# Query and key stacks filled by three transfers each, with channels ordered (dim, head)

### What is the reference?

```python
# x (4, 512, 256) float32; 16 heads of 16 channels; 8 experts, the top 2 for each token, F = 512
mod = (silu(c) @ wmod).reshape(4, 6, 1, -1)
sa, ca, ga, sb, cb, gb = (mod[:, i] for i in range(6))
ga = (2 * (ga >= 0) - 1) * maximum(abs(ga), 0.25)      # gb likewise
h = layernorm(x) * (1 + ca) + sa
q, k, v = ((h @ W.T).reshape(B, T, 16, 16).transpose(0, 2, 1, 3) for W in (Wq, Wk, Wv))
att = q @ k.T / sqrt(16), causally masked
x = x + ga * (softmax(att) @ v, heads merged) @ Wo.T
h = layernorm(x) * (1 + cb) + sb
probs = softmax(h @ gate_w); the two largest weigh their experts
y = sum over chosen e of p_e * ((silu(h @ w1[e]) * (h @ w3[e])) @ w2[e])
x = x + gb * y
```

### Which lines change?

The channels of a projected unit are ordered (dim, head) instead of (head, dim). For this the rows of wq and wk are loaded to another buffer and turned once by ScalarE, in two activations. split_dram holds a unit's parts as [part, dim, head, token], so that a partition stores three separate pieces of 1 KB instead of one of 3 KB, and a stack's row (one part, one dim, 8 heads) reads 8 KB that lie together instead of eight pieces of 1 KB. The parts of k are stored in the order low, middle, high. Each stack is then filled by three transfers instead of six: three parts to the even rows 0 to 94, two to the odd rows 1 to 63, one to the odd rows 65 to 95. The pairs of parts in the sum are the same six, in another order of rows. The matmuls, the evacuations and the list of steps are as before.

```diff
--- before.py
+++ after.py
@@ -29,8 +29,11 @@
 NTERMS = 6
 KS = NTERMS * HD
 KB = KS + 3
-Q_PART = (0, 0, 0, 1, 1, 2)
-K_PART = (0, 1, 2, 0, 1, 0)
+
+
+
+PART_AT = ((0, 1, 2), (2, 1, 0))
+RUNS = ((3, (0, 0), slice(0, KS, 2)), (2, (0, 1), slice(1, 64, 2)), (1, (0, 2), slice(65, KS, 2)))
 STACKS = 3
 
 
@@ -230,7 +233,7 @@
             return ctx.enter_context(nc.semaphore(name))
 
 
-        split_dram = nc.dram_tensor("split_dram", [UNITS, 2, P, 3, T], BF16)
+        split_dram = nc.dram_tensor("split_dram", [UNITS, 2, 3, HD, HU, T], BF16)
         max_dram = nc.dram_tensor("max_dram", [UNITS, HU, 3, T], BF16)
         mod_dram = nc.dram_tensor("mod_dram", [B, 5 * D], F32)
         gb_dram = nc.dram_tensor("gb_dram", [B, D], F32)
@@ -275,6 +278,7 @@
             at += HG * w
 
         wmod_sb = probs_all[:, 0:DK * 6 * D].rearrange("p (j n) -> p j n", j=DK)
+        wqk_rows = z_all[0][:, 0:2 * DK * D].rearrange("p (w j n) -> p w j n", w=2, j=DK)
         mod_rows = probs_all[0:B, DK * 6 * D:DK * 6 * D + 6 * D]
 
         xg = [z_all[0][:, i * ROW:(i + 1) * ROW] for i in range(XG_RING)]
@@ -361,6 +365,8 @@
         small_loaded = sem("small_loaded")
         wmod_loaded = [sem(f"wmod_loaded{n}") for n in range(3)]
         attn_w_loaded = sem("attn_w_loaded")
+        qk_loaded = sem("qk_loaded")
+        qk_turned = sem("qk_turned")
         first_w_loaded = sem("first_w_loaded")
         last_w_loaded = sem("last_w_loaded")
         pool_const = sem("pool_const")
@@ -475,7 +481,7 @@
             wmod_cols = wmod.rearrange("(j p) n -> p j n", p=P)
             sp.dma_start(wmod_sb[:, :, 0:512], wmod_cols[:, :, 0:512]).then_inc(wmod_loaded[0], 16)
             for n, w in enumerate((wq, wk)):
-                sp.dma_start(wqk_sb[:, n], w.rearrange("(j p) n -> p j n", p=P)).then_inc(attn_w_loaded, 16)
+                sp.dma_start(wqk_rows[:, n], w.rearrange("(j p) n -> p j n", p=P)).then_inc(qk_loaded, 16)
             sp.dma_start(wv_sb, wv.rearrange("(j p) n -> p j n", p=P)).then_inc(attn_w_loaded, 16)
             sp.dma_start(wo_sb[:, :, :], wo.rearrange("(j p) n -> p j n", p=P)).then_inc(attn_w_loaded, 16)
             sp.dma_start(gate_sb[:, :, :], gate_w.rearrange("(j p) n -> p j n", p=P)).then_inc(attn_w_loaded, 16)
@@ -548,7 +554,8 @@
                     _, u, w = key
 
                     sp.wait_ge(low_ready, 2 * u + w + 1)
-                    sp.dma_start(split_dram[u, w], parts[w]).then_inc(parts_stored[w], 16)
+                    sp.dma_start(split_dram[u, w].rearrange("a d h t -> (d h) a t"),
+                                 parts[w]).then_inc(parts_stored[w], 16)
                     if w == 1:
 
                         for v in range(2):
@@ -557,10 +564,10 @@
 
                                 sp.wait_ge(st_filled, 2 * SLOTS * (u - STACKS + 1))
                             stack = (q_stack, k_stack)[v][u % STACKS]
-                            for g in range(NTERMS):
-                                part = (Q_PART, K_PART)[v][g]
-                                src = split_dram[u, v, :, part, :].rearrange("(h d) t -> d h t", d=HD)
-                                sp.dma_start(stack[g * HD:(g + 1) * HD, :, :], src).then_inc(stack_loaded[u % STACKS], 16)
+                            for n, first, rows in RUNS:
+                                src = split_dram[u, v, first[v]:first[v] + n]
+                                sp.dma_start(stack[rows, :, :],
+                                             src.rearrange("a d h t -> (a d) h t")).then_inc(stack_loaded[u % STACKS], 16)
                     if early < EARLY and u == 1 and w == 1:
                         load_weights(early, first_w_loaded)
                         early += 1
@@ -697,7 +704,7 @@
                     _, u, w = key
                     n = 2 * u + w
                     pool.wait_ge(mid_ready, n + 1)
-                    pool.tensor_tensor(parts[w][:, 2, :], rest[w], parts[w][:, 1, :], ALU.subtract).then_inc(low_ready, 1)
+                    pool.tensor_tensor(parts[w][:, PART_AT[w][2], :], rest[w], parts[w][:, PART_AT[w][1], :], ALU.subtract).then_inc(low_ready, 1)
                 elif kind == "constants":
                     (early_constants, late_constants)[key[1]]()
                 elif kind == "max_split":
@@ -710,7 +717,7 @@
                     b = key[1] // TT
                     if b == 0:
                         pool.wait_ge(mods_loaded, 32)
-                        pool.wait_ge(attn_w_loaded, 80)
+                        pool.wait_ge(attn_w_loaded, 48)
                     else:
                         wait_filled(pool, ("out_rows", b * TT - 1))
                     pool.tensor_tensor(wog[:, :, :], wo_sb[:, :, :],
@@ -755,6 +762,12 @@
             act.wait_ge(setup_dve, 1)
             act.activation(c_exp[:, :, :], c_cols[:, :, :], ACT.Exp, scale=-1.0).then_inc(c_step, 1)
 
+            act.wait_ge(qk_loaded, 32)
+            for n in range(2):
+                act.activation(wqk_sb[:, n].rearrange("p j (a d h) -> p (j a) d h", a=2, d=HD),
+                               wqk_rows[:, n].rearrange("p j (a h d) -> p (j a) d h", a=2, d=HD),
+                               ACT.Copy).then_inc(qk_turned, 1)
+
             def silu(k):
                 act.wait_ge(gate_mm, k + 1)
                 act.activation(silu_sb, mx[0][:, :], ACT.Silu).then_inc(silu_done, 1)
@@ -779,12 +792,12 @@
                     wait_filled(act, key)
                     if u >= 1:
                         act.wait_ge(parts_stored[w], 16 * u)
-                    act.activation(parts[w][:, 0, :], misc[:, :], ACT.Copy,
+                    act.activation(parts[w][:, PART_AT[w][0], :], misc[:, :], ACT.Copy,
                                    scale=(HD ** -0.5, 1.0)[w]).then_inc(high_ready, 1)
                 elif kind == "split":
                     _, u, w = key
                     wait_evacuated(act, ("project", u, w))
-                    act.activation(parts[w][:, 1, :], rest[w], ACT.Copy).then_inc(mid_ready, 1)
+                    act.activation(parts[w][:, PART_AT[w][1], :], rest[w], ACT.Copy).then_inc(mid_ready, 1)
                 elif kind == "max_rows":
                     u = key[1]
                     wait_filled(act, key)
@@ -875,7 +888,8 @@
             ins.then_inc(setup_mm, 1)
 
             pe.wait_ge(setup_dve, 4)
-            pe.wait_ge(attn_w_loaded, 80)
+            pe.wait_ge(attn_w_loaded, 48)
+            pe.wait_ge(qk_turned, 2)
 
 
             def expert_of(k):
@@ -957,7 +971,7 @@
                         pe.wait_ge(pool_const, CAUSAL_MADE)
                         pe.wait_ge(mod_ready, 1)
                     if n == 0:
-                        pe.wait_ge(stack_loaded[u % STACKS], 16 * 2 * NTERMS * stack_turn(u))
+                        pe.wait_ge(stack_loaded[u % STACKS], 16 * 2 * len(RUNS) * stack_turn(u))
                     if f >= 2:
                         pe.wait_ge(mx_drained, f - 1)
                     bank = mx[f % 2]
@@ -1279,7 +1293,7 @@
                     if n >= 2:
                         dve.wait_ge(low_ready, n - 1)
                     dve.scalar_tensor_tensor(out=rest[w], in0=misc[:, :], scalar=(HD ** -0.5, 1.0)[w],
-                                             in1=parts[w][:, 0, :], op0=ALU.mult, op1=ALU.subtract).then_inc(dve_evac, 1)
+                                             in1=parts[w][:, PART_AT[w][0], :], op0=ALU.mult, op1=ALU.subtract).then_inc(dve_evac, 1)
                 elif kind == "max_fill":
                     _, u, n = key
                     i, h0, nh = max_fill(n)
```

### What does the profiler show before the change?

How to read it: one execution, slowest core, us unless ns; L and a number is a source line. 1 busy time by engine, 2 the same in 40 slices (tenths; PEclk the granted TensorE clock), 3 DMA queues, 4 the chain that set the end, 5 groups by cost and what they waited for, 6 DMA issues and landing times.

```text
span 554.7 us, 10086 instructions
## 1 busy us (share of the span) xinstructions
PE 488.7 (88%) x3514; PEld 352.9 (64%) x3514; DVE 286.7 (52%) x701; ACT 253.2 (46%) x413; POOL 212.5 (38%) x235
## 2 busy tenths in 40 slices
PE   3959697999899898989986899699999999999991
PEld 1432353456464464535542789589999999999981
DVE  4458664875678856777744444852222222323230
ACT  1330153775367554665676256334444444444420
POOL 3420010221342156516426473465444445255522
PEclk9785597999999999989999899989999999999996
DMA  8399645632819056575975333544434343654321
GB/s 288 111 162 218 156 107 65 137 44 76 96 62 152 5 131 118 111 107 194 340 258 207 92 78 59 144 97 86 77 68 77 68 76 68 187 88 84 65 38 19
DMA packets 48194, 64.00 MB, mean 115 GB/s; under 512 B 5380, under 2 KB 38348, under 8 KB 48112
## 3 DMA queue, kind: packets, MB, share of 16 engines
q1 hardware_dynamic: 39120, 48.88, 36.6%
q0 software_dynamic: 9024, 14.47, 14.7%
HBM read 44.05 MB, written 21.39 MB: 118 GB/s over the span
## 4 chain that ended last, share of the span: by engine, by line
PE 62%; DMA 12%; DVE 9%; issue 8%; SPq 3%; POOL 3%; ACT 2%; POOLq 0%; ACTq 0%; DVEq 0%
PE mx L895 25%; PE st L905 11%; DMA arena<-split_dram 6%; PE pv L1010 5%; PE mx L966 4%; PE st L993 3%; SPq L563 3%; DMA split_dram<-arena 3%; PE misc L945 2%; PE mx L970 2%; PE misc L1032 2%; DVE row_max L1291 2%; PE st L887 2%; PE misc L1044 1%; PE st L997 1%
## 5 line engine op out<-in xcount | busy, mean ns | idle before, releaser
L895 PE MATMUL mx<-arena 128*128 128x128 f32 x1248 | 155.3, 279 | 6.2 <-DVE arena L1197 6.2
L895 PEld LDWEIGHTS mx<-arena 128*128 128x128 f32 x1248 | 151.1, 195 | 9.0 <-DVE arena L1197 7.3
L1291 DVE TENSOR_REDUCE row_max<-mx 128x1 f32<-128x512 f32 (+3 forms) x176 | 108.8, 638 | 45.2 <-PE mx L970 43.5
L811 ACT ACTIVATE arena<-st 128x512 f32<-128x512 f32 (+1 forms) x176 | 92.7, 555 | 58.8 <-PE st L997 56.3
L844 ACT ACTIVATE arena<-arena 128x2048 f32 x37 | 70.7, 1911 | 52.3 <-PE mx L895 52.3
L966 PE MATMUL mx<-arena 96*128 96x128 bf16 (+3 forms) x256 | 70.1, 332 | 22.4 <-DMA arena<-split_dram 18.2
L1203 DVE TENSOR_TENSOR arena<-arena,mx 128x512 f32<-128x512 f32 x39 | 26.8, 688 | 113.3 <-PE mx L895 113.3
L905 PE MATMUL st<-arena 128*128 x312 | 74.1, 380 | 1.6 <-DVE arena L1219 0.9
L966 PEld LDWEIGHTS mx<-arena 96*128 96x128 bf16 x256 | 22.8, 104 | 64.4 <-DVE row_max L1291 27.2
L993 PE MATMUL st<-arena 99*128 99x512 bf16 (+3 forms) x256 | 63.2, 306 | 0.5 <-ACT arena L811 0.3
L684 POOL DMA_INDIRECT sum_dram<-arena x25 | 39.7, 1590 | 62.1 <-DVE arena L1219 58.0
(11 more groups left out here) (188 smaller groups left out, 529.7 us busy)
## 6 DMA issues: line engine op xcount, KB each, us to landing
arena<-split_dram SPq DMA_DIRECT2D x96, 128.0 KB, 5.9
arena<-w SPq DMA_DIRECT2D x24, 512.0 KB, 9.1
split_dram<-arena SPq DMA_DIRECT2D x16, 384.0 KB, 2.3
arena<-routed_dram SPq DMA_DIRECT2D x39, 129.5 KB, 2.1
arena<-x SPq DMA_DIRECT2D x3, 512.0 KB, 8.2
arena<-wmod SPq DMA_DIRECT2D x3, 512.0 KB, 6.4
sum_dram<-arena SPq DMA_DIRECT2D x3, 512.0 KB, 8.3
routed_dram<-null_rows SPq DMA_DIRECT2D x9, 129.5 KB, 2.7
```

What stands on the lines that cost most here:

```text
L811: act.activation(probs[k][:, h0:h0 + nh, :], src, ACT.Exp).then_inc(exp_done, 1)
L895: ins = pe.matmul(bank[:, i * P:(i + 1) * P], up_w[k % 2][:, which, j, i * P:(i + 1) * P], xg_cols[:, j, :], start=(i == 0 and j == 0), st ...
L1291: dve.tensor_reduce(row_max[:, u % 2, i, h0:h0 + nh], mx[f % 2][:, 0:nh * w].rearrange("p (h s) -> p h s", h=nh), AX_X, ALU.max).then_inc( ...
```

### What were the times without the change?

| | before |
|---|---|
| median of three runs | 559.5 us |
| profiled execution | 556.5 us, span 554.7 us |
| PE busy | 488.7 us (88%) |
| VectorE, ScalarE, GpSimd busy | 286.7, 253.2, 212.5 us |
| granted TensorE clock, mean of the span | 0.934 |
| granted clock from 40 to 62 us | 0.50 |
| granted clock from 307 us on (248 us) | 0.96 |
| chain that ended last: loads of the stacks, their issue (L563), stores of the parts | 6%, 3%, 3% of the span |
| stack loads, arena<-split_dram | 96 of 128.0 KB, median 5.9 us to landing |
| stores, split_dram<-arena | 16 of 384.0 KB, median 2.3 us to landing |

### What was expected?

PE was taken to bound the kernel, 488.7 of 554.7 us busy. Its 18.2 us of stack waits shrink by about 14, taken as 12 net after waits that come back: 547.5 us, range 540 to 557.

### Did it help?

The kernel now needs 3.5% less time.

The changed kernel takes 540.24 us (median of four runs, 538.37 to 541.65) against 559.77 us before in the same comparison: a ratio of 0.9648 with a 95% interval of 0.9608 to 0.9688, or 19.5 us less.

A forecast was written before the change was run, and what follows sets the result against it.

The forecast's parts named there:

- Where the time is lost: In attention, PE waits 18.2 us in five waits for transfers out of split_dram; about 14 us of this goes.
- waits on VectorE's maxima: Part of the 14 us saved comes back as these waits, which run in step with the same matmuls; no separate size.
- The rate of the loads: Stack loads: pieces grow from 1 KB to 8 KB, 165 to 348 GB/s at full share; 4.5 us of engines, not 9.5.
- When the stacks land: In the third unit, stacks are there 7 to 8 us after the first issue, some 5 us sooner.
- The store: Store to split_dram in 1 KB pieces instead of 3 KB: about 1 us more on the path.
- Net of both: Sooner stacks less the slower store: 4 us sooner a unit, against waits that average 3.6 us.
- Six issues fewer: SyncE issues six stack loads a unit instead of twelve: about 2.8 us less.
- Turning the weights: At the start, ScalarE idles until 14.48 us; two passes of 512 columns need under 2 us and cost nothing.
- The sum: Whole kernel: about 14 us less waiting, part coming back, part perhaps gained on top; 12 us net.
- possible gain on top: Granted clock was 0.50 just after the first stack wait, so part may be gained on top; no size given.
- The way to slower: 1 KB stores land several us later and the clock falls elsewhere, ending at 563 us; slower had chance 0.08.

### Why was the prediction right in direction, near the edge of its range, and wrong in its mechanism?

**Main cause, stated outright.** The kernel became faster because each load of a stack now writes partitions that lie apart instead of 16 neighbours, which raises the rate of the loads (243 GB/s where 147 stood in the third unit), so that TensorE's waits for them fall from 18.2 to 2.8 us. Changing only those rows in the kernel before took it from 559.7 to 546.4 us, 13.4 of the 19.5 us that the whole change gave. Undoing the placement in the changed kernel, with three transfers kept, brought it from 540.2 to 549.7 us; undoing the count as well brought it to 561.1 us, no faster than the kernel before, although it still read pieces of 8 KB. With the placement kept, six transfers gave 543.7, pieces of 1 KB 542.3, and both together 543.6 us, and the intervals of their ratios to the kernel before overlap that of the change.

| rows of a stack's load | transfers | pieces | time us (ratio to before) | waits for the stacks us | span less PE busy us | PE busy us |
|---|---|---|---|---|---|---|
| neighbouring (kernel before) | 6 | 1 KB | 559.7 | 18.2 | 66.0 | 488.7 |
| neighbouring | 6 | 8 KB | 561.1 (1.003) | 18.3 | 65.9 | 492.6 |
| neighbouring | 3 | 8 KB | 549.7 (0.979) | 9.1 | 57.6 | 491.2 |
| every second (kernel before otherwise) | 6 | 1 KB | 546.4 (0.975) | 5.8 | 54.8 | 491.4 |
| every second | 6 | 1 KB | 543.6 (0.970) | 4.5 | 53.5 | 487.7 |
| every second | 6 | 8 KB | 543.7 (0.968) | 4.0 | 53.3 | 489.6 |
| every second | 3 | 1 KB | 542.3 (0.967) | 5.1 | 54.9 | 485.6 |
| every second (the change) | 3 | 8 KB | 540.2 (0.965) | 2.8 | 53.2 | 485.5 |

The column of idle time sorts them by placement alone: 53 to 55 us with every second row, 66 us with six transfers to neighbours. Three transfers to neighbours lie between, and there each transfer covers 48, 32 or 16 partitions instead of always 16. So the count of transfers is worth 11.4 us where rows are neighbours. Where they lie apart it is 1.2 us with pieces of 1 KB and 3.4 us with pieces of 8 KB, which the intervals don't tell from nothing. This fits the view that the two are ways to the same thing, a transfer that covers more of the partitions (the loads to neighbours moved 149 GB/s in six transfers and 167 in three). That the cover counts here, and not the smaller number of issues, is argued and not shown.

Placement alone doesn't give the whole gain. The kernel before with only its rows changed took 6.1 us more than the changed kernel, though the intervals of the two ratios (0.9682 to 0.9823 and 0.9608 to 0.9688) still touch. Their spans lie 7.5 us apart: 1.6 us of that is idle time, and the larger part is time in the matmuls, 491.4 against 485.5 us. What makes the same matmuls take longer or shorter in these traces, no run here isolates.

The page "SBUF — State Buffer" of the Trainium skill, in "Door 1: The DMA port swizzle", says that the rate hangs on how many of 16 ports the partitions of a transfer reach, and that partitions 0 to 15 reach only 4 (104 GB/s at 1 MiB). By its map every second row of a block of 32 reaches 8 ports, rows 0 to 94 in steps of two reach all 16, and rows 0 to 47 reach 8. The order of the rates measured here agrees: 147 GB/s at a full DMA share for 16 neighbours, 167 for the contiguous 48, 32 and 16 rows, 243 for the change. The 147 lies above the 104 that the Trainium skill gives for 4 ports, and the measurement decides; loads that follow each other to different partitions were in flight together here (one was issued every 0.46 us, and one took 5.9 us to land). That it is ports, and not some other effect of the distance between rows, no run here isolates.

The forecast was 547.5 us in a range from 540 to 557. The measured 540.24 us lies 7.3 us below the forecast and only just inside the range.

**Where the time is lost: right.** The prediction said that TensorE waits 18.2 us for the stacks and that about 14 us of this would go. The trace after has 2.8 us, so 15.4 went. It said that part would come back as waits on VectorE's maxima: those rose from 3.5 to 5.3 us.

**The rate of the loads: this step failed.** It was put that pieces of 8 KB move at 348 GB/s where pieces of 1 KB move at 165, read from a stretch of stack traffic and a stretch of expert weights. Those two stretches differ in more than the size of the pieces: the expert weights go to all 128 partitions, the stacks went to 16 at a time. The expert weights also came in rows of 2 KB and not of 8, and about a third of the bytes in the stretch of stack traffic were the unit's stores. Pieces of 1 KB moved at 237 GB/s once the rows lay apart, and pieces of 8 KB at 149 GB/s when they did not. The comparison put down to size what placement does. That the forecast still came out in its range is luck of this change, which alters both at once: the same reasoning promises a gain of several us a unit to larger pieces alone, and the kernel of nearly that shape (six transfers to neighbouring rows, pieces of 8 KB) took 561.1 us, no less than the kernel before.

**When the stacks land: put too early, though the saving was near.** They were put 7 to 8 us after the first issue, some 5 us sooner than before; the trace has 9.7 us in the third unit, where 12.8 stood. In the fifth, sixth and eighth unit it is 8.8 to 9.1 us, 3.9 to 5.0 us sooner than before. The store was charged 1 us more and took 0.25 us more in the third unit (2.58 for 2.33). Net of both the third unit's stacks come 2.8 us sooner, not 4, and those of the three later units come about as much sooner as was put.

**Six issues fewer: right in direction, priced too high.** The prediction put down 2.8 us less a unit for six issues in place of twelve. Twelve issues took 5.55 us and six take 3.67 us, so 1.9 us less, since an issue to every second row costs 0.61 us instead of 0.46. With twelve issues back in the changed kernel it took 543.7 us in place of 540.2, which the intervals don't tell apart.

**Turning the weights: right.** The prediction had ScalarE reorder the rows of wq and wk in an idle stretch at the start, in under 2 us and at no cost. ScalarE does it from 8.64 to 10.67 us, 2.03 us for two passes, and has nothing to do until 14.58 us.

**The sum: 12 us against 16.0 in the traces and 19.5 in the medians.** The waits give 15.4. Other waits take back about 2.6, which leaves the 12.8 us of idle time. The missing 3.2 us are PE's busy time, 488.7 to 485.5. The granted clock points the same way: it was 0.66 before and 1.00 after in the ten microseconds that follow the loads of the third unit, and its mean over the span rose from 0.934 to 0.954. The prediction had named this as a possible gain on top and given it nothing. That the clock is the cause isn't shown: in the kernel before with only its rows changed the mean rose to 0.945, and its matmuls took 491.4 us, more than the 488.7. What separates 16.0 from 19.5 is the choice of the profiled execution of before, the quickest of its kind; its parts can't be read from a trace. The way to slower that the prediction named, stores landing several us later and a clock that falls elsewhere, didn't show: the median store went from 2.3 to 2.6 us, and the mean clock rose.

### What carries over to other kernels?

Before the rate of a slow load is put down to small pieces, look at how many partitions each transfer writes, and which. Transfers to a few neighbouring partitions kept the DMA engines fully busy here and moved little (147 GB/s against 243). Where the consumer doesn't care for the order of the rows (a contraction doesn't), the same rows can be laid out with a stride; what that cost here was a longer issue, 0.61 us a transfer against 0.44. Two stretches compared for a rate should agree in all but the one property that is to be priced.

### What did the runs show of the hardware that was not expected?

- DMA share didn't tell the rate: fully busy engines moved 147 GB/s to 16 neighbouring partitions and 243 GB/s to rows that lay apart.
- Pieces of 1 KB and of 8 KB moved alike at the same placement: 237 and 243 GB/s with rows apart, 147 and 149 with neighbours.
- SyncE takes longer to issue a transfer to every second partition. Six transfers of a unit took 3.67 us to rows apart and 2.64 us to neighbours of the same sizes; twelve took 7.4 us and more to rows apart, against 5.55 us in the third unit of the kernel before. With twelve to rows apart, the DMA share in the third unit was only 0.53 to 0.67, and in the kernel before with its rows changed the last stack of that unit landed 2.2 us after its last issue, where 7.2 us stood; so the issues and no longer the engines bound the load.
- The 3,514 matmuls took between 485.5 and 492.6 us in the eight traces; the cause of the difference stays open.
